# Two of GpSimd's three additions per slot wait for steps of VectorE, and VectorE's numerators move behind a low half

## The chip, the cores and the metric

The kernel runs on one core of a Trainium2 chip. Five engines of that core each work through a queue of their own, in order: TensorE multiplies matrices, VectorE and GpSimd do elementwise work, ScalarE does functions and copies, and SyncE issues transfers. They meet at semaphores. The metric is the device time of one execution in microseconds (us); the median of several executions is compared.

## The reference

Two gated convolutions come first. Behind them the image is turned into tokens (256 per image, 64 channels), and four layers run, each with a layer norm in front and a residual sum behind. Only this part is touched by the change:

```python
t = t + _L2_attn_ref(_ln_t(t), ...)   # window of 16 tokens: sum(g*x) / sum(g), g from a small projection
t = t + _L2_ffn_ref(_ln_t(t), ...)    # 8 experts, the two largest gates of a token, gelu between W1 and W2
t = t + _L3_attn_ref(_ln_t(t), ...)   # causal, over the images (128) for each token position
t = t + _L3_ffn_ref(_ln_t(t), ...)    # 8 experts again
...
def step(carry, inp):                 # in _L3_attn_ref, one step per image
    m, s, num = carry
    e_t, h_t = inp
    m_new = jnp.maximum(m, e_t)
    alpha = jnp.exp(m - m_new)
    p = jnp.exp(e_t - m_new)
    s_new = s * alpha + p                              # the running sum
    num_new = num * alpha[:, None] + p[:, None] * h_t  # the numerator
    c_t = num_new / s_new[:, None]
    return ((m_new, s_new, num_new), c_t)
```

## The kernel before

The convolutions take the first fifth of the time. Then the token part runs as a pipeline over 16 blocks of two images (512 tokens). A step k of the pipeline has two **slots**, A and B, of some 20 us each. A slot does the eight experts of one block as its main work: slot A those of the first expert layer (`f0`), slot B those of the second (`f1`). Beside it, the smaller parts for other blocks run: slot A does the third layer's attention up to its exponentials (`l3`) and prepares the routing of `f1`; slot B does the second layer's attention (`l2`) and prepares the routing of `f0`. What an attention has left over is done at the beginning of the next slot, as its **tail**: slot B has the tail of `l3` (running sums, numerators, division, addition to the tokens), slot A has the tail of `l2` (division and addition). Steps k = -2 to 3 and the last ones are written out; k = 4 to 13 is a loop on every engine. Slot B has a tail from k = 1 on.

The order on every engine is written out by hand in a function `slots`; semaphores do the rest. Names that are needed:

- The eight experts go in four pairs, 0 to 3. For each pair TensorE forms the hidden layer (L822, L823), ScalarE applies gelu (L593), TensorE multiplies with the second weights (L864), and VectorE's `multiply` (L1203) weighs the product into `prod`. `multiply(0)` of a slot belongs to pair 3 of the slot before, `multiply(1)` to `multiply(3)` belong to pairs 0 to 2.
- GpSimd's `add(slot, p)` (L469) sums the pairs in `yT`: addition 1 takes pairs 0 and 1, additions 2 and 3 take one more each. `add(main, 1)` stands in the middle of a slot, in front of the routing weights (L492 to L501) and of the power for the next norm (`power`, L478). `add(main, 2)` stands behind them and waits for the norm that VectorE applies at the beginning of the next slot (L1252). Addition 3 opens the next slot, behind that slot's `multiply(0)`.
- `end_sum` (L883) on TensorE turns `yT` back and waits for all three additions.
- `low_half` (L1263) on VectorE subtracts the rounded half of the tokens (`ts_l` for an attention, `ts_f` for a routing, rounded by ScalarE, L624) from the turned tokens in PSUM. It lets the projection (L918) and the gates of the routing (L941) start on TensorE, which works in order and stops there if they are late.
- VectorE's opening of slot B: `norm_apply` (L1252), `sums` (L1442 to L1446), `multiply(0)`, `numerators(0)` (L1453), `low_half` of `l2`, `numerators(1)` (L1453), `causal_out` (L1460, L1462), `low_half` of `f0` (L1263), `project_sum` (L1337, L1339), `multiply(1)`, and then the routing of `f0`: `route_first` (L1306 on), `largest` (L1288 to L1296), `end` and `multiply(2)`. In slot A it opens with `norm_apply`, `window_mean` and `window_add` (L1400), then `multiply(0)` and `low_half` of `l3`.
- `cv["l3"]` and `cv["l2"]` are semaphores that count VectorE's steps of an attention, `L3_V` and `L2_V` steps for one block. `added` counts the additions.

Of the kernel before, what the change touches and what calls it, by code (L numbers as in the profile page):

```python
# [33 lines left out]
B, C, H, W = 32, 64, 16, 16  # L34
# [38 lines left out]
PREP_L = 2 + 2  # L73
L2_V, L2_WX = 2 + 4 + 8 + 1 + 3, 2 + 4 + 8 + 1
L3_V, L3_ARG = 2 + 4 + 6 + 5 + 5 + 4 + 2, 2 + 4 + 6


class Steps:
# [14 lines left out]
def build(nc, x, consts, sel_img, sel_pair, scal, taps, hw_rows, ws, w2a, w2b, b1, b2, out):  # L93
    with ExitStack() as ctx:
# [3 lines left out]
        def sem(name):  # L98
            return ctx.enter_context(nc.semaphore(name))
# [128 lines left out]
        cv = {c: sem(f"{c}_vector") for c in every}  # L228
# [75 lines left out]
        def slot_a(k):  # L304
            return k if isinstance(k, int) and k < 2 else k * 2 - 2

        def slot_b(k):
            return k * 2 - 1 if not isinstance(k, int) or k < BP else k + BP - 2
# [43 lines left out]
        def norms(slot, k):  # L352

            return k - 1 if slot == "A" else k + 2


        def after(slot, k):
            return ("B", k) if slot == "A" else ("A", k + 1)


        def own_slot(f, b):
            return slot_a(b) if f == 0 else slot_b(b + 2)
# [43 lines left out]
        def _(pool):  # L406
# [52 lines left out]
            def slots(slot, k, main, fin, att, prep, blk, tail, next_att, next_prep):  # L459
                layer, mixture = ("l3", "f1") if slot == "A" else ("l2", "f0")  # L460
                f = 0 if slot == "A" else 1

                def add(slot_no, p):

                    pool.wait_ge(scaled, slot_no * NP + (p + 1))
                    if p >= 2:
                        pool.wait_ge(added, slot_no * (NP - 1) + (p - 1))

                    pool.tensor_tensor(yT[:], prod[:, 0, :] if p == 1 else yT[:], prod[:, p % 2, :], ALU.add).then_inc(added, 1)  # L469

                def power():

                    if next_att is None and next_prep is None:
                        return
                    s, k2 = after(slot, k)
                    lo, hi = chain_range(next_att, next_prep)
                    pool.wait_ge(norm_v[s], norms(s, k2) * NORM_V + NORM_PRE)
                    pool.tensor_tensor(nrs[s][:, lo:hi], nsm[s][:, lo:hi, 5], mhalf[:, lo:hi], ALU.pow).then_inc(norm_p[s], 1)  # L478
                    if next_prep is not None:
                        c = chains[s][1]  # L480
                        pool.wait_ge(norm_v[s], norms(s, k2) * NORM_V + NORM_PRE + 1)
                        pool.wait_ge(norm_p[s], norms(s, k2) + 1)
                        pool.tensor_tensor(nmb[s][:], nsm[s][:, NT:2 * NT, 6], nrs[s][:, NT:2 * NT], ALU.mult).then_inc(bias_done[c], 1)

                def route_weights():

                    if prep is None:
                        return
                    a, t, w = rt[1 - f], rs[1 - f], rw[1 - f]
                    rp = Steps(pool, cp[mixture], prep * PREP_P)  # L490
                    pool.wait_ge(cv[mixture], (prep + 1) * PREP_V)
                    rp.did(pool.tensor_tensor(a[:, BOTH], a[:, ONE], a[:, TWO], ALU.add))  # L492
                    rp.did(pool.tensor_tensor(a[:, TURN], a[:, TWO], a[:, ONE], ALU.subtract))
                    pool.wait_ge(ca[mixture], prep * 5 + 3)
                    rp.wait()
                    rp.did(pool.tensor_tensor(a[:, TURN], a[:, TURN], bc(t[:, TH, :].unsqueeze(2), [P, NT, NE]), ALU.mult))
                    rp.wait()
                    rp.did(pool.tensor_tensor(a[:, WSUM], a[:, BOTH], a[:, TURN], ALU.add))
                    rp.did(pool.tensor_tensor(w[:, :, 0:NE], a[:, BOTH], a[:, TURN], ALU.add))
                    rp.wait()  # L500
                    rp.did(pool.tensor_tensor(w[:, :, NE:2 * NE], a[:, WSUM], w[:, :, 0:NE], ALU.subtract))  # L501
                    assert rp.n == PREP_P

                if fin is not None:
                    add(own_slot(1 - f, fin), NP - 1)
                if main is not None:
                    add(main, 1)
                route_weights()
                power()
                if main is not None:  # L510
                    if next_att is not None:
                        s, k2 = after(slot, k)
                        pool.wait_ge(norm_v[s], norms(s, k2) * NORM_V + NORM_APPLIED)
                    add(main, 2)
# [472 lines left out]
        def _(dve):  # L987
# [162 lines left out]
            def last_maps(g):  # L1150

                both = part(branches[g], 0)
                if g < NG // 2:
                    own.did(dve.tensor_tensor(both, over_rows(gcw, g), over_cols(ghc, g), ALU.add))
                    v(f"v_{g}")
                    own.did(dve.tensor_tensor(both, both, part(xn, g), ALU.mult))
                    v(f"vx_{g}")
                else:
                    dve.wait_ge(conv_p, CONV_P[f"vx_{g}"])
                own.did(dve.tensor_tensor(part(X, g), part(X, g), both, ALU.add))  # L1160
                v(f"vs_{g}")
                for bp in range(g * XG, (g + 1) * XG):
                    own.did(dve.scalar_tensor_tensor(X[:, bp, :], gxn[:, bp, :], logit[:, 2, bp:bp + 1], X[:, bp, :],  # L1163
                                                     ALU.mult, ALU.add))
                assert own.n <= len(CONV_V)
# [5 lines left out]
            def slots(slot, k, main, fin, att, prep, blk, tail, next_att, next_prep):  # L1171
                f = 0 if slot == "A" else 1
                f2 = 1 - f
                layer, mixture = ("l3", "f1") if slot == "A" else ("l2", "f0")
                first_main = isinstance(main, int) and main == 0
                n_att = L3_V if layer == "l3" else L2_V
                la = Steps(dve, cv[layer], 0 if att is None else att * n_att)
# [77 lines left out]
                def low_half(s, c, b, bank):  # L1255

                    if b is None:
                        return
                    halves = (slice(0, D), slice(D, P))
                    for i in range(2):  # L1260
                        rows, others = halves[i], halves[1 - i]
                        dve.wait_ge(ca[c], b * (4 if c in ("l2", "l3") else 5) + 1 + i)
                        s.did(dve.tensor_tensor(pair_of(ts[c][others, :], i), pair_of(mps[bank][rows, 0:BT // 2]),  # L1263
                                                pair_of(ts[c][rows, :], i), ALU.subtract))
# [212 lines left out]
                multiply(0)  # L1477
                if isinstance(k, int) and slot == "B" and k == -1:
                    last_maps(3)
                if slot == "B":  # L1480
                    numerators(0)
                low_half(la, layer, att, "l")
                if slot == "B":
                    numerators(1)
                    causal_out()
                low_half(pr, mixture, prep, "f")
# [117 lines left out]
```

## Time and profile before

| | |
|---|---|
| median of 3 runs | 848.03 us (847.97 to 849.96) |
| the profiled execution | 848.15 us, of which span 846.3 us |
| TensorE matmul busy | 716.0 us, 85% of the span |
| VectorE busy | 628.7 us, 74% |
| ScalarE busy | 530.2 us, 63% |
| GpSimd busy | 283.2 us, 33% |
| L469, addition 1 (out of `prod` alone) | 32 instructions, mean 1280 ns |
| L469, additions 2 and 3 | 64 instructions, mean 1296 ns |
| L1203, `multiply` | 128 instructions, mean 747 ns |

The profiled execution's time is 1.85 us above its span. In the rows further down the columns are: start in us from the beginning of the span, duration in us, engine (PE is TensorE's matmul, DVE is VectorE, ACT is ScalarE, POOL is GpSimd), source line, operation, output and inputs by the program's names, and the count where equal instructions in a row are put together; a duration is then from the first start to the last end. Brackets give the idle time of the engine ahead of the row and what ended it. The trace names areas by the tile they lie in: `X` holds `prod` and `cph`, `gxn` holds `yT` and the normed tokens.

### The profile page before, as it was taken

Reading aid. Unit: us, or ns where it says so; the run is one execution under the profiler, and the core shown is the slowest. Engines: PE = TensorE matmul, PEld = TensorE weight load, DVE = VectorE, ACT = ScalarE, POOL = GpSimd, SP = SyncE. Lnnn points to the kernel's source line nnn. Section 1 sums busy time; section 2 is a strip of 40 time slices with the busy share of each in tenths; the row PEclk is TensorE's granted clock in tenths of the full one; section 3 lists DMA queues with packets and bytes.
Section 4 is the critical chain, followed back from the end, with each engine's and each line's share of the span. In section 5 each row is a group of like instructions: output and inputs, shape, how many; then the busy total and the mean of one; then the engine's idle time right before and its main releaser. Section 6 shows DMA issues by size and latency. Waiting matters only on the chain.

```text
span 846.3 us, 14074 instructions
## 1 busy us (share of the span) xinstructions
PE 716.0 (85%) x3266; PEld 431.6 (51%) x3266; DVE 628.7 (74%) x2196; ACT 530.2 (63%) x1107; POOL 283.2 (33%) x394
## 2 busy tenths in 40 slices
PE   3468713778699999999999999999999999999777
PEld 3467502544455555555555555555555555554443
DVE  6488577477787878787878787888878787866531
ACT  0022002546478777777777778787877777787554
POOL 4453050032133333333334333333333333334131
PEclk9769855689799999999999999999999999999788
DMA  8900000000000000000000000000000000000000
GB/s 193 210 0 1 1 0 1 1 1 1 0 1 0 7 1 8 1 6 0 6 0 6 6 0 6 0 6 0 6 0 6 0 6 1 7 1 7 7 7 7
DMA packets 10240, 10.97 MB, mean 13 GB/s; under 512 B 6304, under 2 KB 8992, under 8 KB 10016
## 3 DMA queue, kind: packets, MB, share of 16 engines
q1 hardware_dynamic: 9840, 9.63, 4.8%
q10 hardware_dynamic: 368, 0.97, 0.5%
q8 instruction: 13, 0.21, 0.1%
q14 instruction: 19, 0.16, 0.1%
HBM read 8.50 MB, written 2.10 MB: 13 GB/s over the span
## 4 chain that ended last, share of the span: by engine, by line
PE 36%; DVE 32%; issue 20%; POOL 7%; ACT 3%; DMA 1%; DVEq 1%; POOLq 1%; ACTq 0%
PE ps L864 14%; PE ps L822 6%; PE ps L823 5%; POOL nrs_B L478 3%; DVE X L1203 3%; POOL gxn L469 2%; DVE ts_l L1263 2%; PE ps L729 2%; DVE ssum L1442 2%; DVE gxn L1252 1%; PE ps L918 1%; DVE X L1047 1%; DVE X L1163 1%; PE ps L941 1%; DVE run_num L1453 1%
## 5 line engine op out<-in xcount | busy, mean ns | idle before, releaser
L593 ACT ACTIVATE xn<-ps,b1s 128x512 f32<-128x512 f32 x512 | 330.8, 690 | 106.8 <-PE ps L823 104.9
L864 PE MATMUL ps<-xn,w 128*64 128x512 f32 x1024 | 248.0, 604 | 12.8 <-DVE X L1203 12.8
L822 PE MATMUL ps<-ts_f,wsx 128*128 128x512 f32 x512 | 220.7, 431 | 3.4 <-ACT T L579 3.0
L823 PE MATMUL ps<-ts_f,wsx 128*128 128x512 f32 x512 | 206.6, 404 | 0.0
L469 POOL TENSOR_TENSOR gxn<-X 128x512 f32<-128x512 f32 x32 | 40.9, 1280 | 339.8 <-DVE X L1203 339.8
L822 PEld LDWEIGHTS ps<-ts_f,wsx 128*128 128x128 f32 x512 | 100.0, 195 | 105.4 <-ACT xn L593 47.7
L1203 DVE SCALAR_TENSOR_TENSOR X<-ps,b2s,X 128x512 f32<-128x512 f32 x128 | 95.7, 747 | 60.9 <-PE ps L864 57.3
L864 PEld LDWEIGHTS ps<-xn,w 128*64 128x64 f32 x1024 | 64.6, 136 | 112.3 <-issue 84.1
L823 PEld LDWEIGHTS ps<-ts_f,wsx 128*128 128x128 f32 x512 | 100.0, 195 | 17.8
L469 POOL TENSOR_TENSOR gxn<-gxn,X 128x512 f32<-128x512 f32 x64 | 83.0, 1296 | 73.0 <-DVE X L1203 45.0
L601 ACT ACTIVATE X<-ps 128x512 f32<-128x512 f32 x128 | 76.4, 597 | 5.6 <-PE ps L855 5.0
L855 PE MATMUL ps<-rT,selpr 128*128 128x512 f32 x128 | 55.8, 436 | 0.0
L704 PE MATMUL ps<-X,cst 128*128 128x128 f32 x128 | 24.1, 375 | 18.9 <-DVE X L1047 10.8
L1263 DVE TENSOR_TENSOR ts_l<-ps,ts_l 64x256 fp32r<-64x256 f32 x64 | 27.0, 422 | 14.4 <-ACT ts_l L624 12.9
L478 POOL TENSOR_TENSOR nrs_B<-nsm_B,mhalf 128x8 f32<-128x8 f32 (+1 forms) x17 | 29.1, 1712 | 24.7 <-DVE nsm_B L1243 24.7
L908 PE MATMUL ps<-cst,gxn 128*128 128x128 f32 x128 | 23.9, 288 | 13.2 <-DVE gxn L1252 9.0
L918 PE MATMUL ps<-wsx,ts_l 128*128 128x128 f32 (+1 forms) x128 | 21.6, 293 | 15.6 <-DVE ts_l L1263 14.5
L1263 DVE TENSOR_TENSOR ts_f<-ps,ts_f 64x256 fp32r<-64x256 f32 x64 | 27.1, 423 | 8.6 <-ACT ts_f L624 7.1
L704 PEld LDWEIGHTS ps<-X,cst 128*128 128x128 f32 x128 | 23.5, 288 | 19.3 <-DVE X L1047 11.2
L664 ACT ACTIVATE rT<-ps 64x256 fp32r<-64x256 f32 x64 | 24.2, 378 | 13.5 <-PE ps L958 11.8
L918 PEld LDWEIGHTS ps<-wsx,ts_l 128*128 128x128 f32 x128 | 17.5, 198 | 28.8 <-DVE ts_l L1263 28.8
L478 POOL TENSOR_TENSOR nrs_A<-nsm_A,mhalf 128x8 f32<-128x8 f32 (+1 forms) x17 | 30.0, 1764 | 4.6 <-DVE nsm_A L1243 4.6
(225 smaller groups left out, 1052.8 us busy)
## 6 DMA issues: line engine op xcount, KB each, us to landing
wsf<-ws SPq DMA_DIRECT2D x2, 1092.0 KB, 13.5
X<-x SPq DMA_DIRECT2D x4, 512.0 KB, 7.5
out<-gxn SPq DMA_DIRECT2D x16, 128.0 KB, 1.7
bands<-taps SPq DMA_DIRECT2D x2, 496.0 KB, 9.6
mix<-sel_img ACTq DMA_DIRECT2D x1, 512.0 KB, 5.1
w<-w2a SPq DMA_DIRECT2D x1, 512.0 KB, 16.2
w<-w2b SPq DMA_DIRECT2D x1, 512.0 KB, 15.9
mhw<-hw_rows SPq DMA_DIRECT2D x16, 32.0 KB, 13.9
```

What stands on the lines that cost most here:

```text
L469: pool.tensor_tensor(yT[:], prod[:, 0, :] if p == 1 else yT[:], prod[:, p % 2, :], ALU.add).then_inc(added, 1)
L478: pool.tensor_tensor(nrs[s][:, lo:hi], nsm[s][:, lo:hi, 5], mhalf[:, lo:hi], ALU.pow).then_inc(norm_p[s], 1)
L593: act.activation(hid[:, e // 2 % 2, e % 2, c, :], hps[e % 2][:, c, :], ACT.Gelu, bias=b1s[:, f, 2 * e + c:2 * e + c + 1]).then_inc(gelu_do ...
L601: act.activation(wb[:, p % 2, :], wps, ACT.Copy).then_inc(wb_ready, 1)
L704: m = pe.matmul(ps[:, bank, half * HB * W:(half + 1) * HB * W], avg, X[:, b, h * W:(h + 1) * W], start=(h == 0), stop=(h == H - 1))
L822: pe.matmul(dst, weights[0], tokens[0], start=True, stop=False)
L823: return pe.matmul(dst, weights[1], tokens[1], start=False, stop=True)
L855: pe.matmul(wps, selpr[:, p * P:(p + 1) * P], rT[ff][:], start=True, stop=True).then_inc(spread_done, 1)
L864: m = pe.matmul(yps[h * D:(h + 1) * D, :], w2[ff][:, 2 * p + h, c, :], hid[:, p % 2, h, c, :], start=(c == 0), stop=(c == NC2 - 1))
L918: m = pe.matmul(mps["l"][:, q * 2 * n:(q + 1) * 2 * n].rearrange("p (r a) -> p r a", r=2), ts[layer][:, q * P:(q + 1) * P], wsx[:, :, at:a ...
L1203: dve.scalar_tensor_tensor(prod[:, q % 2, :], yps, b2s[:, ff, q:q + 1], wb[:, q % 2, :], ALU.add, ALU.mult).then_inc(scaled, 1)
L1263: s.did(dve.tensor_tensor(pair_of(ts[c][others, :], i), pair_of(mps[bank][rows, 0:BT // 2]), pair_of(ts[c][rows, :], i), ALU.subtract))
```

## The change

GpSimd gets two other waits. Ahead of addition 3 in a slot B with a tail it waits until `causal_out` has added the attention to the tokens. Ahead of addition 2 it waited until the norm of the next slot was applied; now, where the slot has an attention, it waits until the tail of this attention has got to a certain step in the next slot: to the end of `sums` in slot B, and to the end of `window_add` in slot A. On VectorE, `numerators(0)` moves from ahead of the `low_half` of `l2` to behind it, and so stands right ahead of `numerators(1)`. No instruction that computes is added or taken away.

```diff
+L3_SUMS = L3_ARG + 5 + 5
...
                 if fin is not None:
+                    if slot == "B" and tail is not None:
+                        pool.wait_ge(cv["l3"], (tail + 1) * L3_V)
                     add(own_slot(1 - f, fin), NP - 1)
...
                 if main is not None:
-                    if next_att is not None:
+                    if att is not None and slot == "A":
+                        pool.wait_ge(cv["l3"], att * L3_V + L3_SUMS)
+                    elif att is not None:
+                        pool.wait_ge(cv["l2"], (att + 1) * L2_V)
+                    elif next_att is not None:
...
                 multiply(0)
...
+                low_half(la, layer, att, "l")
                 if slot == "B":
                     numerators(0)
-                low_half(la, layer, att, "l")
-                if slot == "B":
                     numerators(1)
                     causal_out()
```

On VectorE, the opening of slot B at k = 3 stood like this, from `multiply(0)` to the low half of `f0` (`l3_vector` is `cv["l3"]`, `l2_scalar` is ScalarE's rounding for `l2`):

```order
L1203 SCALAR_TENSOR_TENSOR X<-ps,b2s,X 128x512 [waits added,wb_ready,mm2_done]
L1453 SCALAR_TENSOR_TENSOR run_num<-run_num,sx,X 128x64 [waits l3_vector]
L1453 SCALAR_TENSOR_TENSOR run_num<-run_num,sx,X 128x64
L1263 TENSOR_TENSOR ts_l<-ps,ts_l 64x2x128 [waits l2_scalar] x2
L1453 SCALAR_TENSOR_TENSOR run_num<-run_num,sx,X 128x64 [waits l3_vector]
L1453 SCALAR_TENSOR_TENSOR run_num<-run_num,sx,X 128x64
L1460 TENSOR_TENSOR X<-run_num,crs 128x256 [waits l3_vector]
L1462 TENSOR_TENSOR T<-T,X 128x256 [waits l3_vector]
L1263 TENSOR_TENSOR ts_f<-ps,ts_f 64x2x128 [waits f0_scalar] x2
```

And now, on the same engine at the same place (lines are 7 higher):

```order
L1210 SCALAR_TENSOR_TENSOR X<-ps,b2s,X 128x512 [waits added,wb_ready,mm2_done]
L1270 TENSOR_TENSOR ts_l<-ps,ts_l 64x2x128 [waits l2_scalar] x2
L1460 SCALAR_TENSOR_TENSOR run_num<-run_num,sx,X 128x64 [waits l3_vector]
L1460 SCALAR_TENSOR_TENSOR run_num<-run_num,sx,X 128x64
L1460 SCALAR_TENSOR_TENSOR run_num<-run_num,sx,X 128x64 [waits l3_vector]
L1460 SCALAR_TENSOR_TENSOR run_num<-run_num,sx,X 128x64
L1467 TENSOR_TENSOR X<-run_num,crs 128x256 [waits l3_vector]
L1469 TENSOR_TENSOR T<-T,X 128x256 [waits l3_vector]
L1270 TENSOR_TENSOR ts_f<-ps,ts_f 64x2x128 [waits f0_scalar] x2
```

The first pair of numerators has moved from ahead of the low half to behind it; the rest stands where it stood.

On GpSimd, from the power at the end of slot A of k = 3 to the routing weights of slot B, before (the two rows `gxn<-gxn,X` are additions 2 and 3, the row `gxn<-X` is addition 1 of the next slot):

```order
L478 TENSOR_TENSOR nrs_B<-nsm_B,mhalf 128x8 [waits norm_B_vector]
L483 TENSOR_TENSOR nmb_B<-nsm_B,nrs_B 128x4 [waits norm_B_power,norm_B_vector]
L469 TENSOR_TENSOR gxn<-gxn,X 128x512 [waits added,scaled,norm_B_vector]
L469 TENSOR_TENSOR gxn<-gxn,X 128x512 [waits added,scaled]
L469 TENSOR_TENSOR gxn<-X 128x512 [waits scaled]
L492 TENSOR_TENSOR X<-X 128x32 [waits f0_vector]
```

And now, on the same engine at the same place:

```order
L479 TENSOR_TENSOR nrs_B<-nsm_B,mhalf 128x8 [waits norm_B_vector]
L484 TENSOR_TENSOR nmb_B<-nsm_B,nrs_B 128x4 [waits norm_B_power,norm_B_vector]
L470 TENSOR_TENSOR gxn<-gxn,X 128x512 [waits added,scaled,l3_vector] x2
L470 TENSOR_TENSOR gxn<-X 128x512 [waits scaled]
L493 TENSOR_TENSOR X<-X 128x32 [waits f0_vector]
```

Nothing has changed its place; addition 2 waits for `l3_vector` instead of the norm, and addition 3 waits for `l3_vector` too (at different counts).

## Rows read from the trace of the kernel before

**Rows 1.** The page, chain of work that ended last, shares by engine:

```profile
PE 36%; DVE 32%; issue 20%; POOL 7%; ACT 3%; DMA 1%; DVEq 1%; POOLq 1%; ACTq 0%
```

**Rows 2.** One line, L1442 in `sums`: count, duration in ns (min/median/max), starts:

```profile
L1442 DVE TENSOR_TENSOR ssum<-run_sum,sx x32: 145/160/1256, 206.9 to 793.5; 128x2 f32<-128x2 f32 x32
```

**Rows 3.** Timeline of a slot B in the loop (k = 8), all engines:

```profile
527.91 1.29 POOL L469 TENSOR_TENSOR gxn<-gxn,X 128x512 f32<-128x512 f32 x1 [1.08 <-DVE gxn L1252]
...
530.28 0.77 ACT L624 ACTIVATE ts_l<-ps 64x256 fp32r<-64x256 f32 x2
530.31 0.47 DVE L1453 SCALAR_TENSOR_TENSOR run_num<-run_num,sx,X 128x64 f32<-128x64 f32 x2
...
530.56 1.37 POOL L469 TENSOR_TENSOR gxn<-gxn,X 128x512 f32<-128x512 f32 x1 [1.35 <-DVE X L1203]
...
530.82 0.87 DVE L1263 TENSOR_TENSOR ts_l<-ps,ts_l 64x256 fp32r<-64x256 f32 x2
...
531.72 0.48 DVE L1453 SCALAR_TENSOR_TENSOR run_num<-run_num,sx,X 128x64 f32<-128x64 f32 x2
...
531.75 0.63 PE L918 MATMUL ps<-wsx,ts_l 128*128 128x64 f32 x4 [0.20 <-DVE ts_l L1263]
...
533.15 0.88 DVE L1263 TENSOR_TENSOR ts_f<-ps,ts_f 64x256 fp32r<-64x256 f32 x2
...
534.68 0.75 DVE L1203 SCALAR_TENSOR_TENSOR X<-ps,b2s,X 128x512 f32<-128x512 f32 x1
...
535.84 0.19 DVE L1306 TENSOR_TENSOR X<-ps,sc 128x32 f32<-128x32 f32 x1 [0.42 <-PE ps L941]
...
536.52 0.19 DVE L1290 TENSOR_TENSOR X<-X,rs 128x32 f32<-128x32 f32 x1
...
536.80 0.60 PE L883 MATMUL ps<-cst,gxn 128*128 128x128 f32 x4
```

**Rows 4.** Timeline of the opening of a slot A in the loop:

```profile
508.35 1.11 DVE L1400 TENSOR_TENSOR T<-T,X 128x256 f32 x1
...
510.14 0.77 ACT L624 ACTIVATE ts_l<-ps 64x256 fp32r<-64x256 f32 x2
...
510.54 0.88 DVE L1263 TENSOR_TENSOR ts_l<-ps,ts_l 64x256 fp32r<-64x256 f32 x2 [0.41 <-ACT ts_l L624]
```

**Rows 5.** Timeline of slot B at k = 2, ahead of the loop:

```profile
247.79 0.78 ACT L624 ACTIVATE ts_l<-ps 64x256 fp32r<-64x256 f32 x2
...
249.55 0.88 DVE L1263 TENSOR_TENSOR ts_l<-ps,ts_l 64x256 fp32r<-64x256 f32 x2
...
250.48 0.63 PE L918 MATMUL ps<-wsx,ts_l 128*128 128x64 f32 x4 [1.50 <-DVE ts_l L1263]
...
253.33 0.74 DVE L1203 SCALAR_TENSOR_TENSOR X<-ps,b2s,X 128x512 f32<-128x512 f32 x1
...
254.48 0.19 DVE L1306 TENSOR_TENSOR X<-ps,sc 128x32 f32<-128x32 f32 x1 [0.41 <-PE ps L941]
```

**Rows 6.** Timeline of slot B at k = 3, ahead of the loop:

```profile
288.45 0.78 ACT L624 ACTIVATE ts_l<-ps 64x256 fp32r<-64x256 f32 x2
...
290.04 0.87 DVE L1263 TENSOR_TENSOR ts_l<-ps,ts_l 64x256 fp32r<-64x256 f32 x2
```

**Rows 7.** Timeline of slot B at k = 1, which has no main work:

```profile
208.63 0.78 ACT L624 ACTIVATE ts_l<-ps 64x256 fp32r<-64x256 f32 x2 [0.90 <-PE ps L908]
...
208.94 0.75 DVE L1203 SCALAR_TENSOR_TENSOR X<-ps,b2s,X 128x512 f32<-128x512 f32 x1
...
209.61 1.50 DVE L1453 SCALAR_TENSOR_TENSOR run_num<-run_num,sx,X 128x64 f32<-128x64 f32 x2
...
211.14 0.88 DVE L1263 TENSOR_TENSOR ts_l<-ps,ts_l 64x256 fp32r<-64x256 f32 x2
...
213.48 0.88 DVE L1263 TENSOR_TENSOR ts_f<-ps,ts_f 64x256 fp32r<-64x256 f32 x2
...
214.41 1.02 PE L941 MATMUL ps<-wsx,ts_f 128*128 128x16 f32 x4 [1.71 <-DVE ts_f L1263]
```

## The prediction

> **What bounds the kernel now.** I read the chain of waits first: TensorE holds 36% and VectorE 32% of it [rows 1], so neither alone sets the pace. The timeline of one slot shows why. TensorE works in order and cannot pass its projection L918 before VectorE has made `ts_l`, nor its gates L941 before `ts_f`; VectorE cannot begin the routing before L941. From the routing on VectorE works without a pause to `multiply(2)`, which frees TensorE's next product. A microsecond won or lost at `ts_l` in slot B therefore goes round the whole slot, as long as VectorE reaches the routing in time.
>
> Next, the durations of one line. The two-element sums L1442 take 160 ns in the median and up to 1256 ns [rows 2]. The long ones coincide with GpSimd's additions: addition 2 runs from 527.91 for 1.29 us, in the middle of `sums` [rows 3]. In slot A `window_add` (L1400) takes 1.11 us for 256 elements, where L1263 needs 0.44 a half [rows 4]. So a VectorE operation with two tensors in SBUF stands still until the addition ends. One that reads a tensor from PSUM does not: the low half at 530.82 lies wholly inside addition 3 (530.56 to 531.93) and takes 0.87 us; the one at 533.15, beside which no addition runs, takes 0.88 [rows 3].
>
> **The same collision, three times dear and ten times cheap.** In the loop (k = 4 to 13, ten slots B, all alike) `numerators(0)` takes 0.47 us: it starts at 530.31, just ahead of addition 3 at 530.56, and it is GpSimd that waits (1.37 instead of 1.29 us) [rows 3]. Ahead of the loop the margin goes the other way: at k = 1 the same pair takes 1.50 us [rows 7], and k = 2 and 3 look alike. There the low half, behind it in the queue, starts long after ScalarE has delivered: at k = 2 ScalarE starts its rounding at 247.79 and VectorE its low half at 249.55, and TensorE sits idle for 1.50 us [rows 5].
>
> **The change, part by part.**
>
> *How early can the low half be?* Where VectorE waits for ScalarE, the low half starts 0.40 us behind the rounding's start (510.14 to 510.54, with 0.41 idle put down to ScalarE) [rows 4]. With the additions out of the way, `sums` is shorter by some 1.1 us (1256 less 160 ns) and `numerators(0)` no longer stands in front, so slot B's low half should start at ScalarE's time plus 0.40:
> - loop: 530.28 + 0.40 = 530.68 instead of 530.82, a gain of 0.14 [rows 3];
> - k = 2: 248.19 instead of 249.55, 1.36 [rows 5];
> - k = 3: 288.85 instead of 290.04, 1.19 [rows 6];
> - k = 1: 209.03 instead of 211.14, 2.11 [rows 7]. If `multiply(0)` did not move at all there (it also waits for TensorE), the low half could follow it 0.67 behind, at 209.61: the lower bound is 1.53.
>
> ScalarE's time itself should not move: it hangs on TensorE and its own queue, not on `sums`.
>
> *What the moved numerators cost.* `numerators(0)` held VectorE for 0.51 us (530.31 to 530.82) [rows 3] while ScalarE was still rounding. Behind the low half it is covered by nothing of ScalarE's: `causal_out`, the low half of `f0`, `project_sum` and `multiply(1)` all come 0.51 us later, counted from `ts_l`. The cover is VectorE's idle time ahead of the routing, 0.42 in the loop [rows 3] and 0.41 at k = 2 [rows 5], put down to TensorE's L941. To this come 0.08 us, since an independent instruction can start 0.67 us behind a `multiply` that lasts 0.75 (208.94 and 209.61) [rows 7]. Net for the start of the routing:
> - loop: VectorE -0.14 + 0.51 - 0.42 - 0.08 = -0.13, TensorE -0.14. The later decides, and it is a near tie; allowing a hundredth for rounding I take -0.12, ten times: -1.2;
> - k = 2: VectorE -1.36 + 0.51 - 0.49 = -1.34, TensorE -1.36: -1.3;
> - k = 3, with the same idle time: -1.19 + 0.51 - 0.49 = -1.17: -1.2;
> - k = 1 has no `multiply(1)`; TensorE's gates wait 1.71 us for `ts_f` [rows 7], which comes 2.11 - 0.51 = 1.60 earlier: -1.6 (bound -1.0).
>
> *Slot A.* `window_add` should fall from 1.11 to about 0.4 us, but the low half of `l3` waits for ScalarE with 0.41 us to spare [rows 4]. Nothing is gained; the idle time grows.
>
> *What the later additions hold up.* Behind addition 2 in GpSimd's queue stands addition 3, behind that addition 1 of the same slot, far behind. Waiting for addition 3 are `end_sum` at 536.80 and `multiply(2)`, later still. `causal_out` ended before the low half of `f0` at 533.15; it will end by 533.15 - 0.14 + 0.51 = 533.52. With half a microsecond for the notice and 1.37 for the addition, it is done by 535.4. `end_sum` needs it at 536.66, and VectorE's first routing step with two tensors in SBUF, L1290, stands at 536.52 - 0.13 [rows 3]. Both have a microsecond to spare, and what VectorE does meanwhile reads PSUM. Addition 2 now falls on `multiply(0)`, which reads PSUM as well; even if that were held, it would be over before ScalarE's rounding in the loop, and cost some 0.4 us at k = 1, inside the bound above. I take both at nothing.
>
> *A rule beside a row.* `numerators(1)` starts at 531.72, when addition 3 still has 0.21 us to run, and takes 0.48, as long as the pair at 530.31 within 0.01 [rows 3]. The Trainium skill, SBUF — State Buffer, "Who interferes with whom", says that of two such instructions the second to issue is held until the first is through. Taken as a full hold, that pair would have lost 0.2 us here, the change would hand it back, and the loop would gain the full 0.14 each: 842.7 us. The row shows 0.01, so I leave it out; the collisions at k = 1 to 3 agree with the rule.
>
> *Sum.* 1.2 + 1.3 + 1.2 + 1.6 = 5.3 us off the profiled execution's 848.15 us gives 842.9 us. That execution is 0.12 above the median of 848.03, which matters to nothing here. The last slots (k = 14 on) have no attention in slot B, and VectorE waits there for TensorE; I count nothing for them. Bounds: with TensorE's idle times used up (1.50 at k = 2, 0.20 in the loop) some 1.6 us more, 841.3; with the lower bound at k = 1, no pipelining behind `multiply(1)` (0.08 in twelve slots) and a small new wait, some 2 less, 845.
>
> **Rivals.**
> 1. *VectorE becomes the bound of slot B.* If the idle 0.42 does not cover the moved numerators, because something else on VectorE's way from `ts_l` to the routing stretches, each loop slot is 0.37 later (0.51 - 0.14): +3.7; k = 1 to 3 keep 1.6 + 0.85 + 0.68 = 3.1. That is 848.7 us. For it speaks the near tie; against it that all of that way beside the numerators reads PSUM or runs before addition 3 may start.
> 2. *The early gains don't last.* k = 1 to 3 are where the pipeline fills; the slot behind might wait for another engine, and only the loop's 1.2 would stay: 847.0 us. Against it: VectorE idles there only for TensorE, and TensorE for VectorE [rows 5, 7].
> 3. *Slower: addition 3 is pushed into the routing.* If `causal_out` ends a microsecond later than worked out, the addition reaches L1290, which has two tensors in SBUF, and holds it for up to 1.3 us. At one us in each of 13 slots: 842.9 + 13 = 856 us. It decides from 1.0 us of delay on; nothing in the rows makes so much.
> 4. *The waits hold nothing back.* If the counts waited for were reached early, the moved numerators would run into addition 3 with their 1.3 us stalls behind the low half, and the time would be near or above 848. The counts are those of the steps themselves, so I give it little.
>
> **How the numbers follow.** Forecast 74% (841.3 to 845), rival 1 12%, rival 2 8%, rival 3 4%, rival 4 2%. A change of 0.3% (2.5 us, 845.5) is about the least that can be told from none here. Faster by more: the 74, a third of rival 1, where the tail is half covered, and a quarter of rival 2: 80%. Within 0.3%: 15%. Slower: rival 3 and a little of 4: 5%. The range of 841.3 to 846.4 leaves out the worse parts of the rivals, about 20%.
>
> **What would show it.** L1442 and L1400 without durations above 0.5 us; no numerator pair of 1.5 us; in the loop's slot B idle time ahead of the low half put down to ScalarE's `ts_l`, and VectorE's idle time ahead of L1306 all but gone; TensorE's 1.50 us wait at k = 2 down to about 0.1; addition 3 some 3 us later, inside the low half of `f0`. Wrong would be a loop slot pair that is not shorter than before, idle time of TensorE ahead of L941 or of the product behind `multiply(2)`, or L1290 with a long one.

## The result, and the profile after

| | before | after |
|---|---|---|
| median (lowest to highest) of 6 runs | 849.78 us (847.97 to 850.61) | 841.64 us (840.56 to 843.01) |
| the profiled execution, its span | 848.15 us, 846.3 us | 841.55 us, 839.7 us |
| VectorE busy | 628.7 us | 601.0 us |

The ratio is 0.9912, with a 95% interval of 0.9897 to 0.9927: 0.9% faster. Forecast were 842.9 us, 5.3 below the profiled execution, and a range of 841.3 to 846.4. Between the two profiled executions the gain is 6.6 us, between the medians 8.1: of 26 executions of the kernel before whose clock is listed with the experiments, 13 took 847.9 to 848.6 us at a mean granted clock of 0.922 to 0.923 and 13 took 849.1 to 851.1 us at 0.914 to 0.921, and all three of its traces are of the first kind.

The page after: busy times by engine, shares of the chain of waits, and GpSimd's additions 2 and 3 (busy us, mean ns of one, then the idle time ahead of them and what ended most of it).

```profile
PE 714.8 (85%) x3266; PEld 430.4 (51%) x3266; DVE 601.0 (72%) x2196; ACT 530.2 (63%) x1107; POOL 281.7 (34%) x394
...
PE 38%; DVE 26%; issue 22%; POOL 6%; ACT 6%; DMA 1%; POOLq 1%; DVEq 0%; ACTq 0%
...
L470 POOL TENSOR_TENSOR gxn<-gxn,X 128x512 f32<-128x512 f32 x64 | 82.0, 1282 | 117.9 <-DVE T L1469 53.8
```

VectorE's share of the chain falls from 32% [rows 1] to 26%, and ScalarE's rises from 3% to 6%: the low half now waits for ScalarE. VectorE lost 27.7 us of busy time, the span became 6.6 us shorter; most of what was freed became idle time.

Where the busy time went is read from three single lines after (count, duration in ns as min/median/max, starts): the sums, `window_add` and the numerators.

```profile
L1449 DVE TENSOR_TENSOR ssum<-run_sum,sx x32: 145/160/163, 206.9 to 788.2; 128x2 f32<-128x2 f32 x32
L1407 DVE TENSOR_TENSOR T<-T,X x16: 424/424/427, 141.7 to 703.8; 128x256 f32 x10, 128x256 f32<-128x256 f32 x6
L1460 DVE SCALAR_TENSOR_TENSOR run_num<-run_num,sx,X x64: 275/280/286, 209.9 to 789.5; 128x64 f32<-128x64 f32 x64
```

No long ones are left: 163 ns where 1256 stood [rows 2], 424 where 1.11 us stood [rows 4]. The changed kernel's timeline of slot B at k = 8, the place of [rows 3]:

```profile
523.10 0.15 DVE L1449 TENSOR_TENSOR ssum<-run_sum,sx 128x2 f32<-128x2 f32 x1
...
524.06 0.75 DVE L1210 SCALAR_TENSOR_TENSOR X<-ps,b2s,X 128x512 f32<-128x512 f32 x1
524.29 1.28 POOL L470 TENSOR_TENSOR gxn<-gxn,X 128x512 f32<-128x512 f32 x1 [1.95 <-DVE crs L1453]
...
525.80 0.78 ACT L631 ACTIVATE ts_l<-ps 64x256 fp32r<-64x256 f32 x2
526.20 0.88 DVE L1270 TENSOR_TENSOR ts_l<-ps,ts_l 64x256 fp32r<-64x256 f32 x2 [1.39 <-ACT ts_l L631]
527.11 1.00 DVE L1460 SCALAR_TENSOR_TENSOR run_num<-run_num,sx,X 128x64 f32<-128x64 f32 x4
...
528.60 0.43 DVE L1469 TENSOR_TENSOR T<-T,X 128x256 f32 x1
529.06 0.88 DVE L1270 TENSOR_TENSOR ts_f<-ps,ts_f 64x256 fp32r<-64x256 f32 x2
529.27 1.29 POOL L470 TENSOR_TENSOR gxn<-gxn,X 128x512 f32<-128x512 f32 x1 [3.69 <-DVE T L1469]
...
531.25 0.18 DVE L1313 TENSOR_TENSOR X<-ps,sc 128x32 f32<-128x32 f32 x1
```

Addition 2 now lies on `multiply(0)`, which keeps its 0.75 us, and addition 3 on the low half of `f0`, which keeps its 0.88. The low half of `l2` starts 0.40 us behind ScalarE's rounding, as forecast, with 1.39 us of idle time ahead of it where there was none. The routing (L1313) has no idle time ahead of it any more, where TensorE's 0.42 stood: VectorE is the later one there, by a hair.

At k = 2, the place of [rows 5]:

```profile
246.58 0.77 ACT L631 ACTIVATE ts_l<-ps 64x256 fp32r<-64x256 f32 x2
246.97 0.88 DVE L1270 TENSOR_TENSOR ts_l<-ps,ts_l 64x256 fp32r<-64x256 f32 x2 [1.23 <-ACT ts_l L631]
...
247.90 0.63 PE L925 MATMUL ps<-wsx,ts_l 128*128 128x64 f32 x4 [0.16 <-DVE ts_l L1270]
```

TensorE's wait is 0.16 us where it was 1.50.

To place the gain, I compare the start of the routing in each of the 32 slots with the first trace of the kernel before. Each column is what a stretch became shorter by, in us; "ahead" ends with slot A of k = 1, "behind" begins with the routing of slot B of k = 15. The last five rows come from the experiments below.

| trace | ahead | k = 1 to 3 | k = 4 to 15 | behind | span |
|---|---|---|---|---|---|
| forecast | 0 | -4.1 | -1.2 | 0 | -5.3 |
| changed kernel | -0.02 | -3.73 | -1.46 | -1.41 | -6.62 |
| changed kernel, second trace | -1.20 | -3.55 | -1.52 | -1.10 | -7.37 |
| kernel before, second trace | +0.85 | -0.23 | -0.06 | -0.39 | +0.17 |
| kernel before, third trace | +0.29 | -0.09 | -0.29 | -0.42 | -0.51 |
| only the written-out steps changed | +0.29 | -4.18 | -0.17 | -1.17 | -5.23 |
| only the loop changed | +1.32 | -0.07 | -1.43 | -1.58 | -1.77 |

### The profile page after: what moved, and what is told of

Same layout as the page of the kernel before. It is cut to its first block, busy times and chain, and to the rows that moved or that the text cites. A ratio compares the mean times of both kernels' runs of the same rounds, so it can differ in the third digit from the quotient of the medians.

```text
span 839.7 us, 14084 instructions
## 1 busy us (share of the span) xinstructions
PE 714.8 (85%) x3266; PEld 430.4 (51%) x3266; DVE 601.0 (72%) x2196; ACT 530.2 (63%) x1107; POOL 281.7 (34%) x394
## 4 chain that ended last, share of the span: by engine, by line
PE 38%; DVE 26%; issue 22%; POOL 6%; ACT 6%; DMA 1%; POOLq 1%; DVEq 0%; ACTq 0%
PE ps L871 15%; PE ps L829 6%; PE ps L830 5%; DVE X L1210 3%; POOL nrs_B L479 2%; PE ps L736 2%; ACT gxn L638 2%; POOL gxn L470 2%; DVE ts_l L1270 2%; PE ps L925 1%; ACT xn L600 1%; DVE X L1054 1%; DVE X L1170 1%; PE ps L948 1%; PE ps L862 1%
```

## The experiments

The change has three parts: the **hold of addition 2**, the **hold of addition 3**, and the **move** of `numerators(0)`. With the two kernels, six runs make all eight combinations. Ratios are against the kernel before on the same chip, with their 95% intervals.

**Move and hold of addition 3, without the hold of addition 2**

```diff
-                    if att is not None and slot == "A":
-                        pool.wait_ge(cv["l3"], att * L3_V + L3_SUMS)
-                    elif att is not None:
-                        pool.wait_ge(cv["l2"], (att + 1) * L2_V)
-                    elif next_att is not None:
+                    if next_att is not None:
```

> The change without the later wait of addition 2: it starts as before, at the applied norm; the moved numerators and the wait of addition 3 stay. Theory P (TensorE waits for ts_l, and all that counts is when the low half can start and how long VectorE then takes to the routing): multiply(0) stays where it was (529.65 in the loop), the low half can follow it at 530.32, which is still ahead of ScalarE's 530.68; k = 2: 247.99 ahead of 248.19; k = 3: 288.48 ahead of 288.85; only k = 1 loses, 209.61 instead of 209.03. So some 0.6 us above the changed kernel: 842 to 843 us where that has 841.6. Theory Q (the time follows VectorE's freed time, 27.7 us over the whole run, of which addition 2 holds the larger part): more than half of the gain is lost, 845 to 847 us.

Measured: 841.48 us, 0.9902 (0.9882 to 0.9922). VectorE is busy for 623.4 us, 22 more than in the changed kernel, and the time is the same. In the loop addition 2 still holds a sum for 1.25 us, as this timeline of slot B at k = 8 shows, and the low half still waits for ScalarE, 0.28 us now:

```profile
523.24 1.28 POOL L470 TENSOR_TENSOR gxn<-gxn,X 128x512 f32<-128x512 f32 x1 [1.08 <-DVE gxn L1255]
523.29 1.25 DVE L1445 TENSOR_TENSOR ssum<-run_sum,sx 128x2 f32<-128x2 f32 x1
...
525.60 0.78 ACT L627 ACTIVATE ts_l<-ps 64x256 fp32r<-64x256 f32 x2
526.00 0.88 DVE L1266 TENSOR_TENSOR ts_l<-ps,ts_l 64x256 fp32r<-64x256 f32 x2 [0.28 <-ACT ts_l L627]
```

Beside the other two, this hold counts at k = 1 alone (-0.92 us there instead of -1.58).

**Both holds, without the move**

```diff
-                low_half(la, layer, att, "l")
                 if slot == "B":
                     numerators(0)
+                low_half(la, layer, att, "l")
+                if slot == "B":
                     numerators(1)
```

> Both waits of GpSimd, but the first numerators stay ahead of the low half. Theory P: in the loop they start behind multiply(0) near 524.7 of the changed trace, are held by addition 2 until about 525.5 and are through at 525.9, about when ScalarE's rounding lets the low half begin, so the low half starts within 0.1 us of the changed kernel and the tail behind it is 0.5 us shorter. The loop is then bound by TensorE alone: 0 to 0.03 us per slot less. k = 1 loses some 0.2. In all 841 to 842.5 us, no measurable difference to the changed kernel. Rival R (the move is what makes it work, since held numerators stand in front of the low half): the loop slots lose their 0.12 and more, k = 1 to 3 lose up to 0.5 each, 843.5 to 845 us.

Measured: 840.28 us, 0.9906 (0.9892 to 0.9921). The move isn't needed. The timeline of slot B at k = 8:

```profile
522.36 1.28 POOL L470 TENSOR_TENSOR gxn<-gxn,X 128x512 f32<-128x512 f32 x1 [1.95 <-DVE crs L1453]
522.80 1.12 DVE L1460 SCALAR_TENSOR_TENSOR run_num<-run_num,sx,X 128x64 f32<-128x64 f32 x2
523.85 0.77 ACT L631 ACTIVATE ts_l<-ps 64x256 fp32r<-64x256 f32 x2
524.25 0.88 DVE L1270 TENSOR_TENSOR ts_l<-ps,ts_l 64x256 fp32r<-64x256 f32 x2 [0.34 <-ACT ts_l L631]
...
529.28 0.19 DVE L1313 TENSOR_TENSOR X<-ps,sc 128x32 f32<-128x32 f32 x1 [0.42 <-PE ps L948]
```

The numerators run into addition 2 now and take 1.12 us, and are still done 0.33 us before the low half may start. Ahead of the routing VectorE keeps its 0.42 us of idle time, and a slot gains 0.14 instead of 0.12.

**The hold of addition 3 alone**

```diff
                 if fin is not None:
+                    if slot == "B" and tail is not None:
+                        pool.wait_ge(cv["l3"], (tail + 1) * L3_V)
                     add(own_slot(1 - f, fin), NP - 1)
```

> The kernel before with one wait more: addition 3 waits for the end of the causal part. Nothing else. Theory P: sums are still held by addition 2, numerators(0) no longer by addition 3: the low half starts 0.51 behind the old numerators, at k = 2 248.50 instead of 249.55, likewise at k = 3 and k = 1, about 1.05 us gained in each of three slots; nothing in the loop, where the numerators had escaped by 0.05 us. So 3.1 us below the kernel before on the same chip (0.9963 of it). Theory Q: addition 3 alone held VectorE at three to five places only, 1.3 us each; the loop keeps its stalls, gain below 1 us.

Measured: 844.72 us, 0.9952 (0.9938 to 0.9966). Slots k = 2 and 3 give 1.06 each, the loop nothing. At k = 1 the table's way of counting gives 0.40. Counted inside the slot, the routing follows ScalarE's rounding after 5.80 us where it was 6.84, the 1.04 that was forecast; the rest lies ahead of the rounding, where the stretch since the routing before took 27.76 us at a granted clock of 0.82 instead of 27.11 at 0.87.

**The move alone**

```diff
                 multiply(0)
...
+                low_half(la, layer, att, "l")
                 if slot == "B":
                     numerators(0)
-                low_half(la, layer, att, "l")
-                if slot == "B":
                     numerators(1)
```

> The kernel before with the numerators moved behind the low half and both waits of GpSimd as they were. Theory P: the low half starts as in e1, but the numerators behind it now meet addition 3. Loop: addition 3 runs to about 531.85, the numerators come at 531.59 and lose 0.25, so the routing starts 0.12 later than before, +1.2 us in ten slots. k = 2 and 3: low half 1.36 and 1.19 earlier, the numerators lose 0.2 to 0.3, net about -1.0 each; k = 1: -0.5. Sum -1.3 us against the kernel before, 0.9985 of it, so within noise of it. Rival R (the move is the useful part): most of the change's gain, 0.993 or less.

Measured: 842.66 us, 0.993 (0.9918 to 0.9943): my expectation missed, and the rival, that the move is the useful part, came out. k = 2 and 3 came 1.2 us earlier each, and a loop slot 0.07 earlier where I had it 0.12 later. Timeline of slot B at k = 8:

```profile
526.73 1.29 POOL L470 TENSOR_TENSOR gxn<-gxn,X 128x512 f32<-128x512 f32 x1 [1.36 <-DVE X L1204]
526.84 0.88 DVE L1264 TENSOR_TENSOR ts_l<-ps,ts_l 64x256 fp32r<-64x256 f32 x2 [0.28 <-ACT ts_l L625]
527.75 1.06 DVE L1454 SCALAR_TENSOR_TENSOR run_num<-run_num,sx,X 128x64 f32<-128x64 f32 x4
```

The low half reads PSUM and takes no harm, so it covers the addition up to 527.72. When the numerators start, the addition has 0.27 us left, and the four lose 0.06 (1.06 against 1.00).

**The hold of addition 2 alone.** Addition 3 then follows addition 2 at once, on `numerators(0)`.

```diff
-                    if next_att is not None:
+                    if att is not None and slot == "A":
+                        pool.wait_ge(cv["l3"], att * L3_V + L3_SUMS)
+                    elif att is not None:
+                        pool.wait_ge(cv["l2"], (att + 1) * L2_V)
+                    elif next_att is not None:
```

> The kernel before with addition 2 waiting for sums (slot B) and window_add (slot A), and nothing else. Sums and window_add run free, as in the changed kernel. Theory P: the time is set by when numerators(0) are through, and they now meet both additions. Loop: multiply(0) starts near 528.6, the first numerator is held by addition 2 until 530.06, addition 3 follows at once, and the second numerator is held until about 531.4, so the low half starts near 531.5 instead of 530.82: 0.7 us later in ten slots, 5 to 7 us slower than the kernel before, although VectorE has lost its stalls in sums. k = 1 to 3 change by -0.2 to 0.2. Theory Q (freed time on VectorE counts): faster by 3 us or more.

Measured: 842.19 us, 0.9922 (0.9905 to 0.9939): missed, with the wrong sign. The rival, that freed time on VectorE counts, has the size but not the reason: in the first run 22 us of that time made no measurable difference. Timeline of slot B at k = 8, VectorE, with the pair's instructions apart:

```profile
524.03 0.75 DVE L1208 SCALAR_TENSOR_TENSOR X<-ps,b2s,X 128x512 f32<-128x512 f32 x1
524.69 0.93 DVE L1458 SCALAR_TENSOR_TENSOR run_num<-run_num,sx,X 128x64 f32<-128x64 f32 x1
...
525.55 0.27 DVE L1458 SCALAR_TENSOR_TENSOR run_num<-run_num,sx,X 128x64 f32<-128x64 f32 x1
...
526.16 0.88 DVE L1268 TENSOR_TENSOR ts_l<-ps,ts_l 64x256 fp32r<-64x256 f32 x2 [0.34 <-ACT ts_l L629]
```

And GpSimd in the same stretch:

```profile
524.26 1.28 POOL L470 TENSOR_TENSOR gxn<-gxn,X 128x512 f32<-128x512 f32 x1 [1.95 <-DVE crs L1451]
...
525.62 1.35 POOL L470 TENSOR_TENSOR gxn<-gxn,X 128x512 f32<-128x512 f32 x1
```

Addition 2 ends at 525.54, the first numerator at 525.62. The second runs from 525.55 to 525.82 without loss, and it is addition 3 that is longer (1.35 against 1.28): what stands queued on VectorE goes ahead of GpSimd's next addition. I had let the second numerator wait for that one as well. The whole hold lies in front of ScalarE's rounding, and the low half still has 0.34 us to spare. Addition 3 is over at 526.97, before `numerators(1)`.

**Move and hold of addition 2** (the diff of the run before, and the move)

> The change without the wait of addition 3. Theory P: addition 3 follows addition 2 at once, in the loop from about 530.15 to 531.45, while VectorE waits for ScalarE and then reads PSUM in the low half; it is over when the numerators come at 531.6. So the same slots as the changed kernel, -0.12 in the loop and -1.2 to -1.6 at k = 1 to 3, 841 to 842.5 us. If the wait of addition 3 were needed beside the other two parts, 1 us or more would be lost.

Measured: 841.99 us, 0.9899 (0.9863 to 0.9935), as expected; the loop slots give 0.12. At k = 1 the hold of addition 3 is missed: the addition runs to 211.30 there, the numerators behind the low half start at 210.60 and take 1.50 us instead of 1.00, and the slot gains 1.08 us instead of 1.58, counted from ScalarE's rounding to the routing.

**Only the written-out steps, and only the loop.** All three parts, in the written-out steps alone (k = 1 to 3, and the last ones) and in the loop alone (k is a number in the first and a loop variable in the second).

```diff
-                    if slot == "B" and tail is not None:
+                    if slot == "B" and tail is not None and isinstance(k, int):
                         pool.wait_ge(cv["l3"], (tail + 1) * L3_V)
```

(likewise at addition 2 and at the move; with `not isinstance` for the loop)

> The change only where the slots are written out (k up to 3 and from 14 on); the loop of k = 4 to 13 stays as before. Theory P (the collision of numerators(0) with addition 3 ahead of the low half costs 1.2 to 1.6 us at k = 1 to 3 and nothing in the loop): the routing of slot B comes 1.6, 1.3 and 1.2 us earlier at k = 1, 2, 3, and not at all in the loop; about 4.1 us below the kernel before, up to a microsecond more or less for TensorE's clock in the first and last slots. Theory Q (each of the 20 slots in the loop gives its part): less than 1.5 us.

> The change only in the loop of k = 4 to 13; the written-out slots stay as before. Theory P: 0.12 us a slot B and 0.02 a slot A, 1.4 us below the kernel before (0.9983 of it). Theory Q: most of the gain, 5 us or more, since ten of the thirteen slots B lie there. If the shorter last slots of the changed kernel (1.4 us between k = 15 and the end) come from the change itself, they are missing here.

Measured: 842.14 us, 0.9905 (0.9888 to 0.9921), and 846.15 us, 0.9952 (0.9936 to 0.9969). In the traces the slots do what was forecast: three early slots -4.18 us, ten loop slots -1.43, each without the other. Both times fall by more than these slots explain: by 7.6 and 3.6 us against 849.72, the median of the kernel before on that chip. The loop-only kernel's trace also has 1.58 us less in the last stretch, where its program is that of the kernel before.

**The kernel before a second and a third time, the changed kernel a second time**

> The kernel before, once more, for its trace. If the 1.4 us that the changed kernel gained behind k = 15 are TensorE's clock, which follows when the engine was idle and not this change, this trace too should show the last slots at another length than the first trace of the same kernel, by up to 1.5 us, with unchanged slots in the loop (40.19 us a pair). If it repeats the first trace's last slots within 0.1 us, the change has to do with them.

> The kernel before, traced a third time, for the part of the change's gain that lies outside the slots that were forecast: in the changed kernel's trace 1.4 us came off behind the last attention (from the routing of the last-but-one slot to the end), and every kernel with some part of the change showed 1.1 to 1.6 there, even the one that leaves those steps alone. Theory (it is the spread between executions, with TensorE's granted clock): this trace differs from the first by up to 1.5 us there, and by up to 1.3 us ahead of k = 1, and by under 0.4 us in all slots between. Rival (the change itself brings it): within 0.4 us of the first trace behind the last attention too, as the second trace of this kernel was.

> The changed kernel, traced a second time. Theory: the slots from k = 1 to the last-but-one add up to 5.2 us less than in the first trace of the kernel before, within 0.3 us of what the first trace of the changed kernel gave, and what lies ahead of k = 1 and behind the last attention differs from it by up to 1 us. Rival: 1.1 to 1.6 us less than the kernel before behind the last attention again, as in every changed kernel so far.

Measured: 848.32, 847.64 and 840.81 us; the stretches are in the table above. The middle repeats within 0.4 us. The stretch ahead of k = 1 spreads over 0.9 us with the kernel before and 1.2 with the changed one, so nothing of it is counted. The stretch behind is another matter: three traces of the kernel before lie within 0.42 us, both of the changed kernel are 1.10 and 1.41 below the first, and those of all other versions in this section 0.73 to 1.58 below. That is what the rival said. It goes along with the granted clock. In the last slots TensorE leaves full speed, and the lower stretch falls differently. Windows of 7 us that begin 28 and 35 us behind the routing of k = 15, busy time of each engine, then the granted clock (1.00 is the 2.4 GHz level, 0.5 the 1.2 GHz one); the kernel before:

```profile
814.51:821.51 7.00, 3.80 (x14) 2.93 (x15) 3.29 (x16) 1.92 (x4) 1.43 (x6) 0.68 0.07 21
821.51:828.51 7.00, 7.00 (x26) 4.08 (x25) 0.75 (x1) 5.17 (x11) 0.00 (x0) 0.84 0.00 1
```

the changed kernel:

```profile
809.30:816.30 7.00, 4.38 (x14) 3.44 (x15) 2.81 (x14) 2.44 (x5) 1.42 (x6) 0.56 0.05 19
816.30:823.30 7.00, 6.78 (x27) 3.76 (x26) 0.75 (x1) 5.36 (x11) 0.00 (x0) 0.96 0.00 1
```

and the kernel in which only the loop is changed:

```profile
814.33:821.33 7.00, 4.40 (x14) 3.32 (x15) 2.72 (x13) 2.54 (x5) 1.42 (x6) 0.54 0.06 20
821.33:828.33 7.00, 6.79 (x28) 3.84 (x27) 0.75 (x1) 5.42 (x11) 0.00 (x0) 0.97 0.01 2
```

The low stretch is over earlier (0.54 to 0.56, then 0.96 to 0.97, against 0.68 and then 0.84; the second trace of the changed kernel has 0.51 and 1.00). These windows don't hold all of it. In the first trace of the changed kernel 0.69 of the 1.41 us lie ahead of them, where the clock was 0.61 and 0.91 in the first 14 us behind the routing of k = 15 and 0.50 and 0.79 in the kernel before; in the second trace nothing lies there. The version below that beats both has 0.67 and 0.85 in these windows, much like the kernel before, and is still 0.73 us shorter behind k = 15. Where the program behind k = 14 is untouched the same thing happens, so it is no work of these slots. Why a change further ahead moves it stays open, and that the clock is the whole cause isn't shown.

**A version that beats both.** If the low half of slot B waits for ScalarE's rounding, the rounding should move. On the kernel with both holds and without the move, ScalarE rounds for the attention before it applies one gelu instead of behind it:

```diff
                 for p in range(NP):
-                    gelu(2 * p, 0)
                     if p == 1:
                         stack(layer, att, 3 if slot == "B" else 2, "l")
+                    gelu(2 * p, 0)
```

> A step further, on e2 (both waits of GpSimd, numerators in their old place): ScalarE's rounding of the attention's tokens moves ahead of the gelu of expert 2, so that it comes 0.57 us earlier. Theory P says that the low half waits for ScalarE and TensorE for the low half, in slot A and in slot B: TensorE's projection should come about 0.2 us earlier in each of 20 loop slots, until TensorE's own hidden layer is what ends last, and the time should fall by 3 to 4 us against e2, to 836 to 838 us. Rival: ScalarE's gelus, now 0.8 us later for expert 2, hold TensorE's fifth hidden layer, and the time stays or rises.

Measured: 838.0 us, 0.9856 (0.9837 to 0.9874), with a span 10.23 us below that of the kernel before; a loop slot B is 0.45 us shorter than there, a slot A 0.07. Against the version with both holds the ten steps of the loop give 3.9 us, as expected, but the two spans are only 2.0 apart: the stretch ahead of k = 1 (1.4 us), k = 1 to 3 (0.6) and the last stretch (0.4) are longer in this trace. Timeline of slot B at k = 8:

```profile
522.32 1.28 POOL L470 TENSOR_TENSOR gxn<-gxn,X 128x512 f32<-128x512 f32 x1 [1.95 <-DVE crs L1453]
522.76 1.12 DVE L1460 SCALAR_TENSOR_TENSOR run_num<-run_num,sx,X 128x64 f32<-128x64 f32 x2
523.30 0.78 ACT L631 ACTIVATE ts_l<-ps 64x256 fp32r<-64x256 f32 x2
523.91 0.87 DVE L1270 TENSOR_TENSOR ts_l<-ps,ts_l 64x256 fp32r<-64x256 f32 x2
```

Now the low half starts 0.61 us behind the rounding, without idle time: VectorE is late again, through numerators held by addition 2. In this version the move would have its use (up to 0.61 - 0.40 = 0.2 us a slot, an estimate from these rows); it wasn't tried.

## Why the prediction came out as it did

**Right, and shown by the rows.** The low half at ScalarE's time plus 0.40: 0.40 in the loop, 0.39 at k = 2, and the step in the loop of 0.14 shows undiluted where the numerators aren't moved. The near tie at the routing: 0.12 a slot against -0.13 and -0.14 worked out. The cover by idle time: 0.42 gone, no more. k = 2 and 3: -1.33 and -1.17 against -1.3 and -1.2. Addition 3 ends 4.76 us behind the start of ScalarE's rounding for `l2`; my bound of 535.4 stood 5.1 behind it [rows 3]. It meets no routing step, so rival 3's delay never came. Rival 1 falls with the tie, rival 2 with the early-only kernel, whose 4.18 us last to the end.

**k = 1: right inside the slot, not steady beside it.** The low half came at 209.03 and the gates 1.60 us earlier, as worked out. From ScalarE's rounding to the routing this slot takes 6.82 to 6.84 us in three traces of the kernel before, and 5.26, 5.26 and 5.23 in the two of the changed kernel and the early-only one: 1.6 us less, as forecast. The table counts from the routing before, and so it also holds what changed beside the slot. In the first trace 0.38 went back in the following slot A (19.21 us against 18.83, 18.81 in the second); what did that isn't shown, as the early-only kernel takes 18.83 there at the same granted clock (0.66 against 0.67). In the second trace the stretch ahead of the rounding took 27.72 us at a granted clock of 0.82, where 27.11 us at 0.87 stand in the first traces of both kernels. With this the forecast stretches give 5.1 to 5.2 us against the first trace of the kernel before, some 4.9 against the mean of its three, where 5.3 was forecast.

**Failed: "I count nothing for them".** The last slots gave 1.1 to 1.4 us against the first trace of the kernel before (0.8 to 1.1 against the mean of its three), along with the granted clock and by no work of their own, as above. And the terms don't make the whole gain: 5.3 us would be a ratio of 0.9938, outside the measured interval. That 841.64 us lies inside the range, 0.3 above its lower end, is therefore in part luck. That end was also summed too low: the idle times of TensorE that it uses up (1.50 us at k = 2, 1.35 at k = 3, 1.71 at k = 1, 0.20 in each loop slot) exceed the terms taken by 1.3 us and not by some 1.6, which gives 841.6.

**Overlooked: that the parts can stand in for each other.** I made the low half early by taking away the additions and the numerators in front, together, and asked nowhere which of it was needed. What the low half needs is that VectorE is free at ScalarE's time plus 0.40. All eight combinations show how few of the parts that takes (us per slot B, first traces; k = 1 from ScalarE's rounding to the routing, the others from routing to routing):

| parts | k = 1 | k = 2 | k = 3 | loop | VectorE busy |
|---|---|---|---|---|---|
| move | -0.71 | -1.22 | -1.17 | -0.07 | 626.2 |
| hold 3 | -1.04 | -1.06 | -1.06 | 0.00 | 623.2 |
| hold 2 | -1.71 | -1.34 | -1.19 | -0.14 | 610.6 |
| move, hold 3 | -0.92 | -1.33 | -1.17 | -0.125 | 623.4 |
| move, hold 2 | -1.08 | -1.34 | -1.17 | -0.12 | 603.4 |
| hold 2, hold 3 | -1.60 | -1.34 | -1.18 | -0.14 | 608.9 |
| all | -1.58 | -1.33 | -1.17 | -0.12 | 601.0 |

At k = 2 and 3 the parts are substitutes: each frees most of the same wait, and what is freed beyond it is idle time. In the loop the hold of addition 2 gives all there is, the hold of addition 3 nothing, and the move costs 0.02 a slot once addition 2 is held. At k = 1 the hold of addition 2 counts most, and beside it the move needs the hold of addition 3 (1.08 without it, 1.58 with it).

**Failed: the price of rival 4.** With the numerators running into addition 3 behind the low half I had the time at 848 or above. The move alone is that case and took 842.66 us: in the loop the low half covers all but 0.27 us of the addition. My expectation for that run had this cover, but charged what was left of the addition in full (0.25 us, measured 0.06). For the hold of addition 2 alone I let the second numerator wait for addition 3 as well, and expected 5 to 7 us more than the kernel before where 6.4 less were measured.

**The rule I set aside.** That of two such instructions the second to issue is held until the first is through (the Trainium skill, SBUF — State Buffer, "Who interferes with whom") agrees with the order in time: in the hold-2 kernel the numerator that issues during addition 2 ends 0.08 us behind it, the next one runs free, and addition 3, which issues during that, is the longer one. For the cost it is an upper bound here: the four numerators with 0.27 us of addition left lose 0.06, and the pair of [rows 3] with 0.21 left lost 0.01. With a full hold the loop would have gained 0.14 a slot; it gained 0.12 and 0.13 in the two traces.

## What to carry to other kernels

Ask of a stalled engine when its result is wanted, and not how long it stalls: 22 us of VectorE's busy time between two of these kernels were worth no more than the 0.7 us of one slot at k = 1, and 0.14 us in front of one low half came through in full in each of ten slots. Where several edits free the same wait, try them one by one, and then look at what the step waits for now: moving ScalarE's rounding, found from the new idle time's releaser, brought the ratio to 0.9856, where the change has 0.9912 and both holds without the move 0.9906. An addition on GpSimd that has to lie somewhere lay best here beside VectorE's work that reads PSUM.

## What the runs showed of the hardware beyond this

- A held operation of VectorE loses some 0.2 us less than what is left of the addition: 0.06 with 0.27 left, 0.01 with 0.21 left, and 0.65 with 0.85 left (a numerator of 0.28 us that starts 0.43 us into an addition of 1.28 takes 0.93). Three other slots agree: 0.11 with 0.32 left and 0.20 with 0.40 (the move alone, k = 2 and 1), and 0.50 with 0.70 (move and hold of addition 2, k = 1). Either part of the operation runs while it is held, or the addition lets go before its recorded end; the rows don't show which.
- Between two additions of GpSimd in a row, VectorE's queued numerator gets in, and the second addition is 0.07 us longer.
- Who starts first decides who stalls: in the loop of the kernel before a pair of numerators that starts 0.25 us ahead of the addition makes the addition 0.08 us longer [rows 3], while a sum that starts 0.05 us behind one (523.29 against 523.24, move and hold of addition 3) stands for 1.25.
- Single executions of two kernels (move with either hold) took 836.7 us, 5 below their own medians of 841.5 and 842.0. Their granted clocks (0.929 and 0.927) are the highest of the runs of their kernels; they have no trace, and the cause is open.
